# Graph attention: logit and value halves in PSUM banks of their own, a leaky unit from PSUM, and selectors a group ahead

**Profiler page.** The page is one execution under the profiler, slowest core; times in us unless marked ns, Lnnn a source line. Parts: engine busy times, 40 slices in busy tenths (PEclk is TensorE's granted clock), DMA queues, the critical chain, the costliest instruction groups (busy, mean ns, idle before and its releaser), DMA issues. The chain is left out here.

```text
span 7538.9 us, 198225 instructions
## 1 busy us (share of the span) xinstructions
PE 5941.7 (79%) x47029; PEld 4990.7 (66%) x47029; DVE 5061.7 (67%) x15796; ACT 3776.1 (50%) x19493; POOL 5324.8 (71%) x5045
## 2 busy tenths in 40 slices
PE   2899999999999979999999999999144444444447
PEld 1488888888888845888888888888133333333345
DVE  5588888888888866888888888888633333333334
ACT  3577777777777755777777777777400000000001
POOL 1377777777777724777777777777277777777772
PEclk9999999999999989999999999999555555555555
DMA  5444444455444435444444445544522222222224
GB/s 153 142 139 140 140 140 141 140 141 139 139 141 140 140 113 155 140 139 140 139 142 140 141 140 140 141 141 140 155 53 53 53 53 53 52 52 53 52 52 121
DMA packets 613102, 890.62 MB, mean 118 GB/s; under 512 B 193758, under 2 KB 371989, under 8 KB 612997
## 3 DMA queue, kind: packets, MB, share of 16 engines
q0 software_dynamic: 210800, 542.36, 25.6%
q1 hardware_dynamic: 389459, 340.70, 16.3%
q10 hardware_dynamic: 12738, 6.40, 0.3%
HBM read 819.03 MB, written 69.77 MB: 118 GB/s over the span
## 5 line engine op out<-in xcount | busy, mean ns | idle before, releaser
L944 POOL DMA_INDIRECT a_got<-source_tab,a_index x3328 | 3750.9, 1127 | 1017.5 <-issue 961.0
L981 PE MATMUL a_z_ps<-rel_tabs,a_hot 128*128 128x256 bf16 x16640 | 2374.7, 274 | 47.1 <-issue 21.9
L1458 PE MATMUL s_sum_ps<-s_got,s_sel 128*128 x3328 | 924.6, 452 | 1174.5 <-issue 489.3
L1415 POOL DMA_INDIRECT s_got<-h_tab,s_index x1563 | 1495.3, 957 | 480.2 <-issue 422.4
L1458 PEld LDWEIGHTS s_sum_ps<-s_got,s_sel 128*128 128x128 f32 x3328 | 762.1, 325 | 1336.8 <-issue 1329.5
L981 PEld LDWEIGHTS a_z_ps<-rel_tabs,a_hot 128*128 128x128 bf16 x16640 | 1461.2, 98 | 242.3 <-issue 75.3
L1484 DVE TENSOR_TENSOR acc<-acc,s_sum_ps 128x129 f32 x1664 | 482.1, 290 | 1217.7 <-PE s_sum_ps L1458 1087.3
L990 PE MATMUL a_z_ps<-a_got,ident 128*128 128x128 f32 x6656 | 1069.8, 291 | 153.2 <-DMA a_got<-source_tab,a_index 144.8
L1084 DVE TENSOR_SCALAR a_hot<-a_row_sb,iota_part 128x512 bf16<-128x512 bf16 x3336 | 1158.3, 348 | 14.6 <-DMA a_row_sb<-row_tab 14.6
L1031 ACT ACTIVATE a_msg<-a_msg,a_wgt 128x128 f32<-128x128 f32 x3328 | 1064.8, 404 | 155.5 <-DVE a_wgt L1154 155.5
L1116 DVE SCALAR_TENSOR_TENSOR acc<-acc,a_shrink,a_sum_ps 128x129 f32 x3328 | 1109.2, 333 | 9.4 <-DVE acc L1116 2.6
(11 more groups left out here) (223 smaller groups left out, 5316.5 us busy)
## 6 DMA issues: line engine op xcount, KB each, us to landing
a_row_sb<-row_tab SPq DMA_DIRECT2D x834, 256.0 KB
a_got<-source_tab,a_index POOLq DMA_INDIRECT x3328, 3.3
source_tab<-t_out SPq DMA_DIRECT2D x98, 256.0 KB, 2.1
s_got<-h_tab,s_index POOLq DMA_INDIRECT x1563, 2.5
own_tab<-t_out SPq DMA_DIRECT2D x98, 128.0 KB, 2.1
a_col<-cols_tab SPq DMA_DIRECT2D x208, 32.0 KB
t_own<-own_tab SPq DMA_DIRECT2D x14, 448.0 KB, 3.9
u_own<-own_tab SPq DMA_DIRECT2D x14, 448.0 KB, 4.3
```

The costliest lines, as they stand in the source:

```text
L944: pool.indirect_dma_start(got[:, g, j, :, :].rearrange("p f d -> p (f d)"), None, C.source_tab, bass.IndirectOffsetOnAxis(ap=index[:, par, ...
L981: pe.matmul(z_ps[g % 2][:, j, :], hot[:, g % 2, pack, j, :], C.rel_tabs[:, n, :, :].rearrange("p f d -> p (f d)"), start=(n == 0 and j % 2 ...
L1415: pool.indirect_dma_start(got[:, t % RING, 0:D], None, C.h_tab, bass.IndirectOffsetOnAxis(ap=index[:, t:t + 1], axis=0)).then_inc(got_in[t ...
L1458: mm = pe.matmul(sum_ps[j // 2][:, j % 2, 0:AW], sel[:, g % 2, j, :], rows[:, bass.ds(place[j], AW)], start=True, stop=True)
```

**Starting point.**

| what | value |
|---|---|
| time, median of 3 runs | 7535.59 us (7532.07 to 7542.46) |
| time of the profiled execution | 7540.89 us, span 7538.9 us |
| busy over the span | PE 79%, PE loads 66%, DVE 67%, ACT 50%, POOL 71% |
| first attention layer, 370 to 2680 us | PE busy 2216.38 of 2310 us, granted clock 1.00, DMA share 0.50 |
| second attention layer, 3000 to 5450 us | PE busy 2219.08 of 2450 us, granted clock 0.97, DMA share 0.51 |
| sums over neighbours, 5450 to 7400 us | PE busy 913.12 of 1950 us, granted clock 0.50 |

**Task.**

```python
for l in range(2):
    xj, xi = x[src], x[dst]                      # rows of 128
    attn_in = concat([xj, rel_emb[edge_type], xi])
    h = leaky_relu(attn_in @ A1_w[l] + A1_b[l], negative_slope=0.2)
    e = h @ A2_w[l] + A2_b[l]                    # one logit per edge
    alpha = segment_softmax(e, dst, n)
    gate = sigmoid(edge_conf * G_w[l] + G_b[l])
    msg = (alpha * gate)[:, None] * (xj @ Wv_w[l] + Wv_b[l]) * rel_emb[edge_type]
    x = relu(segment_sum(msg, dst) + x @ W0_w[l] + W0_b[l])
```

**Change tried.** The two halves of z get a PSUM bank each: the relation matmuls are made once 128 columns wide for the value half (tile v, with a semaphore of its own) and once for the logit half (tile z). The leaky unit becomes a plain sum of z plus a sum of max(z, 0) times a constant row; the tables carry A2 times 1 or 0.2, and the row is 4 or -0.8. VectorE makes the positive part from PSUM in one instruction, and ScalarE sums z and it afterwards; the absolute value is gone. The row of column numbers, against which selectors are compared, is copied to PSUM once a layer, and a group's selectors are made one group earlier, between bend and weigh. Messages wait for the value half in place of ScalarE's sum. The loads of the tables of the sums move into the middle of a batch.

```diff
-            done(dve.tensor_scalar(signs[:, :], C.a2_row[:, :], 0.0, 0.8, ALU.is_ge, ALU.mult))
-            done(dve.tensor_scalar(C.a2_sign[:, :], signs[:, :], -0.4, None, ALU.add))
+            done(dve.tensor_scalar(signs[:, :], C.a2_row[:, :], 0.0, None, ALU.is_ge))
+            done(dve.tensor_scalar(C.a2_bend[:, :], signs[:, :], 4.8, -0.8, ALU.mult, ALU.add))
+            done(dve.tensor_scalar(signs[:, :], signs[:, :], -0.8, 1.0, ALU.mult, ALU.add))
+            done(dve.tensor_tensor(C.a2_row[:, :], C.a2_row[:, :], signs[:, :], ALU.mult))
...
-        bent = K.sb("bent", [P, GROUP, D])
-        unread = K.sb("unread", [P, 2, GROUP, D], BF16)
+        bent = K.sb("bent", [P, 2, GROUP, D])
+        unread = K.sb("unread", [P, GROUP, D], BF16)
...
-        z_ps = [K.two_banks(f"z_ps{i}", GROUP, 2 * D) for i in range(2)]
-        logit_ps = K.ps("logit_ps", [BATCH, P])
-        small_ps = K.ps("small_ps", [P, 4, BATCH])
+        z_ps = [K.ps(f"z_ps{i}", [P, GROUP, D]) for i in range(2)]
+        v_ps = [K.ps(f"v_ps{i}", [P, GROUP, D]) for i in range(2)]
+        norm_ps = K.ps("norm_ps", [P, 4 * P])
+        logit_ps = norm_ps[0:BATCH, 0:P]
+        small_ps = norm_ps[:, P:P + 4 * BATCH].rearrange("p (a b) -> p a b", a=4)
+        iota_ps = K.ps("iota_ps", [P, P])
...
-                    if norm:
-                        sums_tables(k, 1 - par)
+                        if norm and g == 2:
+                            sums_tables(k, 1 - par)
...
                     wait_alone(pool, msg_ready, k * GPB + (g - GPB + 1), passed)
+                    wait_alone(pool, z_ready, k * GPB + (g - GPB + 1), passed)
...
                         for j in range(GROUP):
-
+                            for n, pack in enumerate(RELP):
+                                mm = pe.matmul(v_ps[g % 2][:, j, :], hot[:, g % 2, pack, j, :],
+                                               C.rel_tabs[:, n, 1, :], start=(n == 0 and j == 0),
+                                               stop=(n == len(RELP) - 1), skip_group_check=True)
+                        mm.then_inc(v_ready, 1)
+                        waits(pe, straight_summed, grp - 1)
+                        for j in range(GROUP):
                             for n, pack in enumerate(RELP):
                                 pe.matmul(z_ps[g % 2][:, j, :], hot[:, g % 2, pack, j, :],
-                                          C.rel_tabs[:, n, :, :].rearrange("p f d -> p (f d)"),
-                                          start=(n == 0 and j % 2 == 0), stop=False, skip_group_check=True)
+                                          C.rel_tabs[:, n, 0, :], start=(n == 0 and j == 0), stop=False,
+                                          skip_group_check=True)
...
-                    if norm and g == 0:
-                        act.wait_ge(bent_ready, k * GPB)
-                        sum_bent(q, GPB - 1)
-                    if logits and g > 0:
-                        act.wait_ge(bent_ready, k * GPB + g)
-                        sum_bent(par, g - 1)
...
                     if logits:
-                        act.wait_ge(z_ready, k * GPB + (g + 1))
-                        waits(act, bent_summed, k * GPB + g)
-                        act.activation(bent[:, :, :], z_ps[g % 2][:, :, 0:D], ACT.Abs).then_inc(bare_ready, 1)
+                        act.wait_ge(bent_ready, k * GPB + (g + 1))
                         for j in range(GROUP):
                             n = g * GROUP + j
-                            total = act.activation(unread[:, g % 2, j, :], z_ps[g % 2][:, j, 0:D], ACT.Copy, scale=0.6,
+                            total = act.activation(unread[:, j, :], z_ps[g % 2][:, j, :], ACT.Copy,
                                                    accum_out=straight_sum[:, par, n:n + 1])
                         total.then_inc(straight_summed, 1)
+                        act.wait_ge(straight_summed, k * GPB + (g + 1))
+                        for j in range(GROUP):
+                            n = g * GROUP + j
+                            total = act.activation(unread[:, j, :], bent[:, g % 2, j, :], ACT.Copy,
+                                                   accum_out=bent_sum[:, par, n:n + 1])
+                        total.then_inc(bent_summed, 1)
+                        act.wait_ge(bent_summed, k * GPB + (g + 1))
...
+            dve.tensor_copy(iota_ps, C.iota_free[:, :]).then_inc(cleared, 1)
...
-                dve.tensor_tensor(sel[:, g % 2, :, :], C.iota_free[:, :].unsqueeze(1).to_broadcast([P, GROUP, P]),
+                dve.tensor_tensor(sel[:, g % 2, :, :], iota_ps.unsqueeze(1).to_broadcast([P, GROUP, P]),
                                   col[:, par, COL_DST - 1, n:n + GROUP].unsqueeze(2).to_broadcast([P, GROUP, P]),
                                   ALU.is_equal).then_inc(sel_ready, 1)
...
-                    dve.wait_ge(bare_ready, k * GPB + (g + 1))
-                    dve.tensor_tensor(bent[:, :, :], bent[:, :, :],
-                                      C.a2_sign[:, :].unsqueeze(1).to_broadcast([P, GROUP, D]), ALU.mult
-                                      ).then_inc(bent_ready, 1)
+                    dve.wait_ge(z_ready, k * GPB + (g + 1))
+                    waits(dve, bent_summed, k * GPB + (g - 1))
+                    dve.scalar_tensor_tensor(out=bent[:, g % 2, :, :], in0=z_ps[g % 2][:, :, :], scalar=0.0,
+                                             in1=C.a2_bend[:, :].unsqueeze(1).to_broadcast([P, GROUP, D]),
+                                             op0=ALU.max, op1=ALU.mult).then_inc(bent_ready, 1)
...
-                    dve.wait_ge(straight_summed, k * GPB + (g + 1))
+                    dve.wait_ge(v_ready, k * GPB + (g + 1))
                     dve.tensor_tensor(msg[:, par, g * GROUP:(g + 1) * GROUP, 0:D], got[:, g, :, 1, :],
-                                      z_ps[g % 2][:, :, D:2 * D], ALU.mult).then_inc(msg_ready, 1)
+                                      v_ps[g % 2][:, :, :], ALU.mult).then_inc(msg_ready, 1)
...
                     if logits:
                         bend(g)
+                    next_selectors(g)
```

More of the change, by code:

```diff
@@ L867, in attention @@
         hot_ready = K.sem("hot_ready")
+        v_ready = K.sem("v_ready")
         z_ready = K.sem("z_ready")
         straight_summed = K.sem("straight_summed")
-        bare_ready = K.sem("bare_ready")
         bent_ready = K.sem("bent_ready")
@@ L945, in emit @@
                             got[:, g, j, :, :].rearrange("p f d -> p (f d)"), None, C.source_tab,
-                            bass.IndirectOffsetOnAxis(ap=index[:, par, g * GROUP + j:g * GROUP + j + 1], axis=0)
+                            bass.IndirectOffsetOnAxis(ap=index[:, par, n:n + 1], axis=0)
                         ).then_inc(got_in[n], 16)
@@ L980, in emit @@
                             for n, pack in enumerate(RELP):
+                                mm = pe.matmul(v_ps[g % 2][:, j, :], hot[:, g % 2, pack, j, :],
[5 more added lines that the diff above has]
+                            for n, pack in enumerate(RELP):
                                 pe.matmul(z_ps[g % 2][:, j, :], hot[:, g % 2, pack, j, :],
-                                          C.rel_tabs[:, n, :, :].rearrange("p f d -> p (f d)"),
-                                          start=(n == 0 and j % 2 == 0), stop=False, skip_group_check=True)
+                                          C.rel_tabs[:, n, 0, :], start=(n == 0 and j == 0), stop=False,
+                                          skip_group_check=True)
                             for s in range(3):
-                                pe.matmul(z_ps[g % 2][:, j, 0:D], hot[:, g % 2, 3, j, :],
+                                pe.matmul(z_ps[g % 2][:, j, :], hot[:, g % 2, 3, j, :],
                                           node_q[:, bass.ds(place[j] + s * D, D)],
@@ L989, in emit @@
                             pe.wait_ge(got_in[g * GROUP + j], k * 16 + 16)
-                            last_mm = pe.matmul(z_ps[g % 2][:, j, 0:D], C.ident[:, :], got[:, g, j, 0, :],
+                            last_mm = pe.matmul(z_ps[g % 2][:, j, :], C.ident[:, :], got[:, g, j, 0, :],
                                                 start=False, stop=True, skip_group_check=True)
@@ L995, in emit @@
                     if norm and g == 0:
+                        waits(pe, norm_step, k * NS - NS)
                         wait_alone(pe, bent_summed, k * GPB, passed)
-                        pe.matmul(logit_ps[:, :], straight_sum[:, q, :], C.ident[:, :], start=True, stop=False)
-                        pe.matmul(logit_ps[:, :], bent_sum[:, q, :], C.ident[:, :], start=False, stop=True
-                                  ).then_inc(logit_ready, 1)
+                        pe.matmul(logit_ps, straight_sum[:, q, :], C.ident[:, :], start=True, stop=False,
+                                  skip_group_check=True)
+                        pe.matmul(logit_ps, bent_sum[:, q, :], C.ident[:, :], start=False, stop=True,
```

(53 more changed lines are left out.)

**Forecast.** GpSimd's gathers bound the attention layers at 5.73 us a group, then TensorE would; winning TensorE's 234 us wait for rows plus a little from VectorE, 0.30 us x 832 groups = 250 us, gave 7285 us, range 7130 to 7450 us.

**Effect.** The kernel now needs 5.2% less time.

The kernel after takes 7140.88 us (median of 4, 7137.02 to 7144.01) against 7539.02 us before, a ratio of 0.9476 with a 95% interval of 0.9464 to 0.9487: 398 us less. In the same stretch of the first attention layer 764 gathers are made in 1000 us where 698 were, so a group takes 1000 / 191 = 5.236 us in place of 5.731 us; 0.495 us x 832 groups is 412 us, so the gain lies in the attention layers.

A forecast was written before the change was run, and what follows sets the result against it.

The forecast's parts named there:

- the direction: Sign of the whole kernel's time change: faster 0.85, same 0.04, slower 0.11.
- the gathers set the pace: Attention layers, kernel before: GpSimd has nothing left, so the 4 gathers of a group set its period, 5.73 us.
- the PSUM operands bring them to 0.95 us: Compare and multiply get one PSUM operand each: mean gather from 1131 ns towards 0.95 us, 5.0 us a group.
- a gather takes 1.67 us because it runs beside the compare: GpSimd's uneven gathers: one takes 0.94 us, one beside the selector compare, which read two SBUF operands, 1.67 us.
- TensorE then sets the period: Attention layers after the change: with gathers shorter, TensorE in place of GpSimd sets a group's period.
- thirteen narrow matmuls cost what eight did: TensorE step: relation matmuls double at half width, 53 to 55 ns each; thirteen cost about 0.71 us, as before.
- The way to the slow side: TensorE weight loads of 98 ns set the pace: 1.27 us a step, 1.86 ms lost, near 9160 us; slower 0.11.
- TensorE can win its wait for rows: TensorE's load queue in attention: 49 us in 1000 waiting for gathered rows, over about 4770 us, 234 us to win.
- a VectorE that runs ahead: VectorE no longer waits for ScalarE before bend and weighing: a little more than 234 us, 250 us in all.
- the range that was given: Forecast time of the whole kernel: 7130 to 7450 us around 7285 us.

**Why the direction was right and the size too small.**

The main cause of the measured 398 us is that value half and logit half got PSUM banks of their own, so that VectorE makes the messages without waiting for ScalarE to finish with the logit half. That separation alone, put into the kernel before with everything else left, took it from 7529.6 to 7199.8 us, 330 us. Of these 235 us are the one wait: put back, the time is 7434.3 us. The Trainium skill, "PSUM — Partial Sum Buffer", section "PSUM bank collisions raise a hardware error", says that two engines must not use one bank, in the same group of 32 partitions, at the same time; no run here shows it, and it is why the wait could not be taken away with the halves in one bank.

The wait lasts 43.3 us in 1000, that is 0.25 us a group or 206 us over the 832 groups, so its price is near its own length. Where it shows is GpSimd. In the kernel before its gathers fill the time: 4 x (1.131 + 0.305) us is 5.74 us, and a group takes 5.73 us. Their length is not fixed. One of 1.67 us started at 1512.22, when VectorE was in this scan of the softmax, kernel before:

```profile
1512.09 0.39 DVE L1176 TENSOR_TENSOR_SCAN a_after<-a_mask,a_logit 16x128 f32<-16x128 f32 x1
```

The selector compare follows at 1512.41; scan and compare, with two SBUF inputs each, run on without a pause until 1513.06, and the gather ends 0.83 us later. What counts is not the overlap with the compare but which of the two was first, the gather or the run of such operations. Over 1000 to 2000 us of the kernel before, 162 gathers started within a run with the compare in it (0.12 us or more ahead of its end), and all 162 ended 0.81 to 0.84 us after the run. The 86 gathers in whose first 0.94 us such a run began took 0.94 or 0.95 us. With the halves apart, the same operations and the same inputs, 47 gathers start within such a run and the mean gather is 1026 ns for 1131; with the wait put back it is 123 gathers and 1096 ns. The Trainium skill, "SBUF — State Buffer", section "Who interferes with whom", says that a VectorE instruction with two SBUF inputs contends with a GpSimd instruction that reads SBUF, and that one with at most one does not, outside the two-port modes. The trace agrees for the compare and the multiply: with one input of each in PSUM the mean gather is 958 ns. That fewer gathers start within such a run once the wait is gone is seen in the traces; why the rhythm settles so was not forced by any run.

Long gathers are not the wait's only price. With both constant rows in PSUM and gathers at 957 to 958 ns, the separation still took the kernel from 7260.8 to 7190.3 us, some 70 us.

Point by point:

- That the gathers set the pace, and that the PSUM operands bring them to 0.95 us, was right as a mechanism: moving the two constant rows to PSUM alone gave 269 us, and the gathers came to 958 ns, in the kernel after to 952 ns. The reading that a gather takes 1.67 us because it runs beside the compare was too simple, as said above. As a cause the step was incomplete: separating the halves alone gave 330 us with both rows in SBUF, both together only 339 us (7190.3 us), and TensorE was then busy 994.78 of 1000 us. In the finished kernel the selector's row back in SBUF cost nothing (7139.2 against 7140.9 us); a bend from SBUF was not tried there. The two parts are substitutes to a large part.
- That TensorE then sets the period, and that thirteen narrow matmuls cost what eight did, was right: TensorE is busy 1000 of 1000 us, narrow matmuls start every 56 ns, 0.73 us a step against 0.71. The way to the slow side, a load pace of 98 ns, did not happen.
- That TensorE can win its wait for rows, 234 us, and only a little more from a VectorE that runs ahead, 250 us in all, holds the term that was mis-sized: 16 us for VectorE's freedom from ScalarE. Joining the halves again in the kernel after, gathers at 954 ns, cost 157 us. VectorE's wait returned (115.4 us in 1000), and TensorE waited 27.6 us for VectorE to empty its sums. The waits of the kernel before, 1000 to 2000 us, had all three of these lines, and the kernel after has only the last, at 10.1 us:

```profile
DVE a_msg L1133 <- ACT a_unread L1068: 43.3, 131, 0.4
...
PEld a_sum_ps L965 <- DVE acc L1116: 19.3, 85, 0.3
PEld a_z_ps L981 <- issue: 16.2, 66, 0.3
```

  I had put a price on one of TensorE's waits and next to none on the others. With the 49.0 us for rows its load queue waited 84.5 us in 1000; 74.4 us of them went, and over some 4770 us of attention that is 355 us (an estimate from these rows), much nearer to the measured 398 than 250. The time of 7140.9 us lies only 11 us above the lower end of the range that was given, so it was the width of the range that covered it, not the sum.
- The last 49 us, from 7190.3 us with rows in PSUM and halves apart to 7140.9 us, belong to what else the change holds: the positive part in place of the absolute value, the selectors a group ahead, the loads of the tables of the sums in another place. Selectors put back into their old place cost 0.041 us a group in the first layer, 34 us over all; the rest was not separated. Nor was it tried which of the other effects of the separate banks gives its remaining 95 us.

**What to carry to other kernels.**

An engine that is full may be full because another engine's rhythm lengthens its work: look at the shortest of its instructions, and at what was already running when the long ones started, before taking the mean as its cost. Two fixes of one bottleneck may each be enough alone, so try each by itself and both before crediting one. Where two engines read results of one PSUM bank in turn, a bank each can take the wait away: here a wait of VectorE of 43.3 us in 1000, 206 us over the layers, was worth 235 us, though VectorE was busy only 818.16 of the 1000 us.

**What the runs showed that was not expected.**

- A gather of 0.95 us is held up by a run of VectorE operations with two SBUF inputs each that is already under way when it starts: where the compare was in the run, the gather ended 0.81 to 0.84 us after it in 162 of 162 cases of the kernel before, up to 2.12 us after its own start. The multiply by signs acts like the compare: of 88 gathers that started while it ran, 84 ended 0.8 us after it. A run that began after the gather cost it nothing (86 gathers with the compare, 90 with the multiply, 0.94 to 0.95 us).
- The two scans of the softmax by themselves, which work on 16 partitions, did little: with the compare's row in PSUM, gathers that started within them took 0.94 to 1.11 us. Why they hold a gather until the compare when its inputs are both in SBUF stays open.
- Moving one VectorE instruction per group to another place in the loop, with the number of instructions unchanged, brought a load of instructions into each pass of the second layer's loop (100 instruction packets in 1000 us, none in the first layer's stretch, none in the kernel after). VectorE stood still 3.6 us and 2.2 us in each of 20 passes (72.8 and 43.0 us), and the kernel lost 372 us against the kernel after, of which only some 34 us go with the place of the selectors itself.
